# Where the spiking stage's turned weights are loaded: masked attention or experts' stage

**Profiler page.** The page is one execution under the profiler, slowest core; times in us unless marked ns, Lnnn a source line. Parts: engine busy times, 40 slices in busy tenths (PEclk is TensorE's granted clock), DMA queues, the critical chain, the costliest instruction groups (busy, mean ns, idle before and its releaser), DMA issues. The chain is left out here.

```text
span 3840.6 us, 136151 instructions
## 1 busy us (share of the span) xinstructions
PE 3625.5 (94%) x48176; PEld 2864.0 (75%) x48176; DVE 3060.1 (80%) x5266; ACT 2225.8 (58%) x4529; POOL 2254.2 (59%) x3320
## 2 busy tenths in 40 slices
PE   6999999995799999999999997799999989999999
PEld 4777777774578888888888886466666668888888
DVE  4888888885777777777777776699889867777777
ACT  3777777775444444444444443587778765555554
POOL 5666666665244443333333334477667778877777
PEclk9999999998899999999999998899999999999999
DMA  4677777774434433343433433688988952333332
GB/s 128 196 209 205 211 209 214 211 206 146 127 101 111 103 93 98 89 100 85 102 87 99 90 91 90 168 226 223 216 216 223 221 147 75 75 76 80 75 75 72
DMA packets 851944, 534.94 MB, mean 139 GB/s; under 512 B 264053, under 2 KB 826424, under 8 KB 851176
## 3 DMA queue, kind: packets, MB, share of 16 engines
q1 hardware_dynamic: 850248, 525.48, 52.3%
q0 software_dynamic: 1056, 0.75, 0.1%
HBM read 267.26 MB, written 230.95 MB: 130 GB/s over the span
## 5 line engine op out<-in xcount | busy, mean ns | idle before, releaser
L1579 ACT ACTIVATE phase_spare<-phase_loop_hid,phase_b1T 128x128 f32<-128x128 f32 x2048 | 586.1, 369 | 711.8 <-PE phase_loop_hid L194 700.8
L1137 DVE TENSOR_REDUCE phase_loop_mx<-phase_loop_score 128x8 f32<-128x1024 f32 x512 | 623.3, 1217 | 104.4 <-PE phase_loop_score L886 101.5
L1545 PE MATMUL phase_loop_moe_y<-phase_w,phase_spare 128*128 x2048 | 693.6, 379 | 0.4 <-DVE phase_spare L1600 0.2
L1045 ACT ACTIVATE phase_loop_pt<-phase_loop_scoreT 128x1024 f32<-128x1024 f32 x448 | 458.8, 1024 | 184.9 <-PE phase_loop_scoreT L926 181.8
L1547 PE MATMUL phase_loop_moe_y<-phase_w,phase_spare 128*128 x2048 | 558.2, 273 | 0.0
L192 PE MATMUL phase_loop_hid<-phase_loop_moe_h,all_w_first_hi 128*128 128x128 f16 x2048 | 449.0, 219 | 0.0
L193 PE MATMUL phase_loop_hid<-phase_loop_moe_h,all_w_first_hi 128*128 128x128 f16 x2048 | 448.9, 219 | 0.0
L193 PE MATMUL phase_loop_hid<-phase_loop_moe_h,phase_w_hi 128*128 128x128 f16 x2048 | 448.9, 219 | 0.0
L194 PE MATMUL phase_loop_hid<-phase_loop_moe_h,all_w_first_lo 128*128 128x128 f16 x2048 | 448.9, 219 | 0.0
L194 PE MATMUL phase_loop_hid<-phase_loop_moe_h,phase_w_lo 128*128 128x128 f16 x2048 | 448.8, 219 | 0.0
L192 PE MATMUL phase_loop_hid<-phase_loop_moe_h,phase_w_hi 128*128 128x128 f16 x2048 | 448.8, 219 | 0.0
(11 more groups left out here) (301 smaller groups left out, 11186.0 us busy)
## 6 DMA issues: line engine op xcount, KB each, us to landing
qk_scratch<-phase_loop_qk SPq DMA_DIRECT2D x192, 256.0 KB, 3.1
phase_loop_cin<-in_ctx SPq DMA_DIRECT2D x128, 256.0 KB, 4.9
x_scratch<-phase_loop_x SPq DMA_DIRECT2D x128, 256.0 KB, 3.0
h_scratch<-phase_loop_hr SPq DMA_DIRECT2D x128, 256.0 KB, 3.8
phase_loop_qS<-qk_scratch SPq DMA_DIRECT2D x384, 64.0 KB, 2.8
phase_loop_kS<-qk_scratch SPq DMA_DIRECT2D x384, 64.0 KB, 2.4
ks_scratch<-ct_scratch SPq DMA_DIRECT2D x384, 64.0 KB, 2.5
all_w_first_lo<-ks_scratch SPq DMA_DIRECT2D x128, 192.0 KB, 4.6
```

The lines of the kernel that those rows point to most:

```text
L1045: act.activation(pt[n % len(pt)][:, :, :], score_t_bank[:, :].rearrange("p (j n) -> p j n", j=HB2), ACT.Exp, scale=exp_scale).then_inc(s_e ...
L1137: v.tensor_reduce(to, score_bank[:, :].rearrange("p (h j n) -> p h j n", h=2, j=CH), AX.X, ALU.max).then_inc(s_mx.sem, 1)
L1545: pe.matmul(o[:, :], hh[n % NH][:, j, :], row, start=half == 0 and j == 0, stop=False, skip_group_check=True)
L1579: i = act.activation(hf[n % NF][:, j, :], hid(u, n)[:, j * S:(j + 1) * S], ACT.Gelu, bias=w["b1"][:, bass.ds(e * HB + (4 * half + j), 1)], ...
```

**Starting point.**

- time, median of 3: 3846.34 us (lowest 3843.47)
- span of the profiled execution: 3840.6 us
- mean granted TensorE clock: 0.977
- PE busy: 3625.5 us (94%)
- DVE busy: 3060.1 us (80%)
- ACT busy: 2225.8 us (58%)
- POOL busy: 2254.2 us (59%)
- DMA traffic: 534.94 MB, mean 139 GB/s

**Computes.**

```python
x = x + _L0_xattn_ref(_layernorm(x), ctx_1024, ctx_1024, w_q, b_q, ...)      # 16 heads, softmax
x = x + _L0_ffn_ref(_layernorm(x), Wg, bg, W1, b1, W2, b2)                   # 8 experts, 2 of them per sequence
x = x + _L1_xattn_ref(ctx_1024, ctx_1024, _layernorm(x), mask, 16, Wv, ...)  # masked attention
x = x + _L1_ffn_ref(_layernorm(x), W_fc, W_proj)                             # spiking
```

```python
# experts: e is one expert per sequence, for each of the two best gates
h = jax.nn.gelu(jnp.einsum('bsd,bdh->bsh', x, W1[e]) + b1[e][:, None, :], approximate=False)
y = jnp.einsum('bsh,bhd->bsd', h, W2[e]) + b2[e][:, None, :]
out = out + gate_scores[..., i:i + 1] * y

# spiking: W_fc is 1024 x 256, W_proj is 256 x 1024
h = jnp.square(jax.nn.relu(jnp.einsum('bsd,fd->bsf', x, W_fc)))
y = jnp.einsum('bsf,df->bsd', h, W_proj)
# five steps of mem = 0.9 * mem + y - reset; the share of steps that fire is the output
```

**Modification.** The four turned loads leave the SyncE tasks of the masked attention and become a task of the experts' stage, again from unit 32 on, one in every three units, with lag 1 and as the last task of a step. Ahead of the first one SyncE waits for the last stores of the pieces. The semaphore `s_late` now belongs to the experts' stage: SyncE waits for it at the end of that stage, and TensorE no longer does at the first spiking unit. `b2` gets 8 KB per partition of its own, since `region` is now overwritten during the experts' stage.

```diff
@@ attention: SyncE
-                    if first:
-                        n = ahead_of(u, SPLIT_AHEAD + AHEAD)
-                        if n is not None:
-                            split_ahead.load(sp, n)
-                        return
-                    n, at = divmod(u.no - units // 2, 3)
-                    if n in range(4) and not at:
-                        to, src = (w["wf"], io["wfr"]) if n < 2 else (w["wp"], io["wpr"])
-                        sp.dma_start(to[n % 2], src[n % 2], transpose=True).then_inc(s_late, 16)
+                    n = ahead_of(u, SPLIT_AHEAD + AHEAD)
+                    if n is not None:
+                        split_ahead.load(sp, n)
...
-                run_steps(sp, tasks + [(0, ahead)], units, DEPTH, **follow("sync", sp))
-                if not first:
-                    sp.wait_ge(s_late, 64)
+                run_steps(sp, tasks + ([(0, ahead)] if first else []), units, DEPTH, **follow("sync", sp))
@@ experts
-        s_b2, s_b2x = k.sem("m_b2"), k.sem("m_b2x")
+        s_b2, s_b2x, s_late = k.sem("m_b2"), k.sem("m_b2x"), k.sem("m_late")
+        w["b2"] = k.sb("b2", [P, EXP * D], F32)[:, :]
...
+                def load_turned(u):
+
+                    n, at = divmod(u.no - units // 2, 3)
+                    if n in range(4) and not at:
+                        if n == 0:
+                            for s in range(2):
+                                d_ls.wait(sp, Unit(0, len(pieces) - 2 + s))
+                        to, src = (late["wf"], io["wfr"]) if n < 2 else (late["wp"], io["wpr"])
+                        sp.dma_start(to[n % 2], src[n % 2], transpose=True).then_inc(s_late, 16)
...
                 run_steps(sp, [(5, store_turned), (4, turn), (3, store_late), (2, load_late), (0, load), (1, stack_k),
-                               (3, store_rows), (3, store)], units, 3)
+                               (3, store_rows), (3, store), (1, load_turned)], units, 3)
+                sp.wait_ge(s_late, 64)
@@ spiking: TensorE
                     d_h.wait(pe, u)
-                    if u.no == 0:
-                        pe.wait_ge(before["late"], 64)
@@ build
-            w["b2"] = region[:, 0:EXP * D]
```

More of the change, by code:

```diff
@@ L545, in attention @@
         s_xb, s_hrh, s_hr = g("s_xb"), g("s_hrh"), g("s_hr")
-        s_late = k.sem("s_late")
         if first:
@@ L567, in attention @@
         more = then and then(k, half_banks(score_bank) + half_banks(score_t_bank), [ring3[0], av_bank], pt, {
-            "scores": s_mx, "weights": s_e, "products": s_av, "sums": s_ye, "early": (s_ql, s_mte), "h": d_h, "x": d_x1, "late": s_late})
+            "scores": s_mx, "weights": s_e, "products": s_av, "sums": s_ye, "early": (s_ql, s_mte), "h": d_h, "x": d_x1})
         def follow(engine, eng):
```

**Effect.** Change in run time: -0.37%.

| | before | after |
|---|---|---|
| time, median | 3840.8 us (9 runs: eight from 3832.53 to 3846.34, one of 10041.99) | 3825.22 us (9 runs, 3821.92 to 3831.77) |
| profiled execution, span | 3840.6 us | 3820.1 us |
| PE busy | 3625.5 us | 3614.2 us |
| mean granted clock | 0.977 | 0.98 |

The time after is 0.9963 of the time before, with a 95% interval of 0.9953 to 0.9972: of 3840.8 us that is 14 us less, 11 to 18. The ratio is taken without the one execution of 10041.99 us. The two profiled executions lie 20.5 us apart; the one of after is the fastest of its nine. So where the traces say 20, the timed runs say 14.

What follows compares the result with a forecast made beforehand. The prediction took PE to set the pace in the masked attention and to be busy throughout the experts' stage. It summed 3846 - 18 (loads leave masked attention) + 1 (experts' stage) = 3829 us, range 3820 to 3842.

Steps and rivals of the forecast that it cites:

- The loads leave the masked attention, a gain of 17 to 20 us: Masked attention: four slices after the turned loads lack 343 matmuls, 19.7 us of PE time; removing the loads gains 17 to 20.
- The turning load pushes the small transfer of the stacked queries back on busy DMA engines: Masked attention: DMA engines 0.78 to 0.95 busy delay the queries, so PE waits 13.5 us in 150, then runs slowly.
- SyncE waits 10 us a unit in the experts' stage, so the loads fit and cost 0 to 2 us: Experts' stage: a load of a few us every third unit fits SyncE's waits for VectorE, 214 us in 400; costs 0 to 2.
- The second bias' memory moves no work: The second bias' own memory: claimed to move no work, with no term in the sum.
- The other side: Experts' stage: turning loads hold back turned activation loads, PE loses say 6 us each and falls to low clock; 3852 us.

**Why the prediction was right, and where its mechanism was not.**

The main cause: the four turned loads (DMA loads of 512 KB with `transpose=True`) cost time in the masked attention because issuing each one holds SyncE, the engine that issues nearly all DMAs, for 3.3 to 4.5 us, in a stage where its list of DMA issues is nearly full (about 1.4 us of waits in a unit of 11 us). What stands behind in the list, the loads of the stacked queries above all, is issued late by most of the hold: 13.2 us late in all, of 15.3 us held. TensorE waits for them, 3.0 to 3.6 us each time, and runs at the lower clock for a few us. In the experts' stage SyncE has about 11 us of waits in a unit of some 22 us, and the same loads cost nothing there. By the two traces the masked attention became 19.8 us shorter, of 20.5 us in all.

- **The time.** 3829 us were forecast, a gain of 17 us; 3825.22 us were measured, a gain of 14 us by the ratio 0.9963 (11 to 18 us). The forecast started from a median of three runs, 3846 us (3843.47, 3846.34 and one of 10041.99), which with nine runs became 3840.8 us.
- **The loads leave the masked attention, a gain of 17 to 20 us.** Right in place: with the four loads added again to the masked attention, and everything else left as changed, the kernel took 3840.36 us, 1.0 times the time before. The count was done on one trace, as 343 matmuls fewer in four slices of 12.5 us, 19.7 us of PE time. It counted the effect and so did not depend on what caused it, which is why the time came out although the cause given for it was wrong. The pair of traces agrees (the masked attention went from 707.4 to 687.6 us), the timed runs give 14 us. One term varies from run to run: the granted clock. In the trace before, the four slices had 0.86, 0.73, 0.73 and 0.73. As the clock has two levels, a slice at 0.73 was at the lower one for 0.27 / 0.5 of it; the four together lost at most (0.14 + 3 x 0.27) x 12.5 = 11.9 us of full clock. In the trace with the loads added again, the slices that fell had 0.86, 0.97 and 0.76, 5.1 us, and there the stage lost 16.3 us and not 19.8. How much of the loss is the clock's and how much the waits' no run separates.
- **The turning load pushes the small transfer of the stacked queries back on busy DMA engines.** This step was wrong. With forty loads of 1 KB in the place of the four turned ones, which hold SyncE for 23.9 us and move next to nothing, the kernel took 3845.15 us, 1.0002 times the time before: the whole gain lost, with the DMA engines only 0.54 to 0.61 busy in the slices of the holes. With four plain loads of the same 512 KB, which hold SyncE for 0.42 us each and land after the same 7 us, it took 3832.15 us, 0.997 times the time before, most of the gain kept. The small transfer was late because it was issued late. The sign in the trace was there: in the kernel before, the load's issue on SyncE stands at 2718.91 us with 3.32 us, every issue after it follows without a gap, and the stacked queries' come at 2723.47, 13.4 us after those of the unit before, where 10.8 us is usual. From issue to landing they took 4.1 us in the median, and 3.3 us is usual, so a push on the way is a small part of the delay.
- **SyncE waits 10 us a unit in the experts' stage, so the loads fit and cost 0 to 2 us.** Right, at the lower end, though the unit was misread: it is some 22 us (SyncE's first issue of a unit stands at 1693.55 and then at 1715.23 us), and 19 was the number of waits in the 400 us, 11.3 us each; another 20 us were waits for DMAs and for PE, and so not all was VectorE's. The issues took 1.8 to 3.8 us there, PE stayed busy for 400 of 400 us, SyncE's waits for VectorE went from 214.2 to 206.8 us in 400, and the stage ended at 2379.0 instead of 2379.4 us. This step, unlike the one before, was argued from SyncE's time, and that was the quantity that counted in both stages.
- **The second bias' memory moves no work.** Right, within the interval of 4 to 5 us: it was present in the run with the loads added again, and that run equals the kernel before.
- **The other side.** The fear that turned loads hold back the turned activations in the experts' stage and PE falls to the low clock did not come true: the clock stayed at 1.00 in all windows from 1600 to 2000 us.

The Trainium skill, "DMA: Bandwidth & Descriptors", section "Issuing engines are not separate DMA queues", says that issuing takes time on the sequencer "which is usually small relative to the DMA itself". For the plain load this case agrees, 0.42 us of 6.8. For a turned load it does not: 3.3 to 4.5 us of about 7, and the measurement decides. By the Trainium skill, "Perfetto Trace Analysis", section "DMA Instruction — HWDGE (DVE, Sync)", the issuing engine's span in a profile lasts until the descriptors are generated, and only then is it free for the next instruction; the SyncE lines agree, since the next issue begins 0.04 to 0.05 us after the turned load's span.

The clock added to the cost. Three lines of PE in the kernel before, where it had waited for the stacked queries:

```profile
2730.41 0.40 PE L886 MATMUL phase_loop_score<-all_w_first_lo,all_w_first_hi 48*128 48x128 f16 x8 [2.98 <-DMA all_w_first_hi<-qk_scratch]
2731.75 0.40 PE L896 MATMUL phase_loop_scoreT<-all_maskT,all_identb 64*64 64x512 bf16 x2
2732.13 0.62 PE L896 MATMUL phase_loop_score<-all_mask,all_identb 64*64 64x512 bf16 x2
```

PE waited 2.98 us; 1.7 us after it had resumed, the mask's matmuls that had taken 0.40 us took 0.62, and the slice's granted clock was 0.86. All four waits of 3.0 to 3.6 us in the kernel before brought such a fall; in the other three the first matmuls after the wait took 0.61 us already. In the run with the loads added again, a wait of 2.9 us and one of 2.3 us brought one, and one of 2.8 us and one of 1.9 us did not: the clock stayed at full speed. The page "TensorE: Matmul & The Clock Gate", section "What's actually happening", of the Trainium skill ties the gate between 1.2 and 2.4 GHz to how busy the array has been; the falls at the waits agree, though the length of the wait alone does not tell which of them brings one.

**What to carry to other kernels.**

Count the time of the engine that issues the DMAs like that of any other: its issues a unit, its waits a unit, and the longest single issue, for one long issue delays every one behind it in the list. Before calling a stage bound by DMA traffic, compare the bytes with the hold; a few tiny loads in the place of a big one tell them apart. Move a costly issue to the stage where its engine waits longest, and do not cut it into pieces before having seen what one piece holds: here 32 pieces of 64 KB held SyncE for 41 us, and the four whole loads of the same bytes for 14.5 us.

**What the runs showed of the hardware.**

- A turned load of 512 KB from DRAM into SBUF held SyncE for 3.3 to 4.5 us in the masked attention, and for 1.8 to 3.8 us in the experts' stage, where the DMA engines were 0.4 busy. A piece of 64 KB held it for 1.12 to 1.18 us in the median and for 3.06 us at most. So a part of a turned issue does not shrink with its size, and a part seems to grow with how busy the DMA side is; why, no run here shows.
- A plain load held it for 0.42 us in the median, at 1 KB and at 512 KB alike; single ones of 1 KB took up to 1.56 us.
- A turned and a plain load of 512 KB landed after the same time, 7.0 and 6.8 us in the median.
